# Three stages of a two-layer transformer in one block: rooms handed over by waits, late keys behind queries, value products in pieces, last turn put forward

### What does this kernel compute?

```python
x = _layernorm(x + attn0(x))       # 32 query heads, 8 key heads of 64, rotary, causal
x = _layernorm(x + ffn0(x))        # hadamard mix, up and gate (256 -> 1024), silu, mix, down

def attn1(x):                      # 16 heads of 16
    q, k, v = split(x @ w_attn, 3)
    att = einsum('bhqd,bhkd->bhqk', q, k) / sqrt(16)
    att = softmax(where(causal, att, -inf))
    return merge(einsum('bhqk,bhkd->bhqd', att, v)) @ w_proj
x = _layernorm(x + attn1(x))

def ffn1(x):                       # 8 experts of 128, top 2, and a shared one of 512
    combine = top2_weights(softmax(x @ w_gate))
    act = silu_and_mul(einsum('th,ehf->etf', x, w_gate_up))
    routed = einsum('te,eth->th', combine, einsum('eti,eih->eth', act, w_down))
    return routed + silu_and_mul(x @ w_sh_gate_up) @ w_sh_down
x = _layernorm(x + ffn1(x))
```

### What does the change do?

The first attention loses only its widened identity and mask. The three later stages become functions that return five engine programs, and one block runs them one after the other, so engines no longer meet between them. Rooms that a later stage takes over are named outside, and explicit waits guard them. In the second attention:

- the second half of the new rows is turned as soon as all four tiles are normalized, and the rest of the keys of one pair is taken while VectorE waits for the root;
- of keys and queries only the first pair is projected ahead of the first scores; the second pair of queries comes after two heads' scores and the second pair of keys after the second head's turn; products use the rounded input first (BY_WEIGHT), and wait for its rest later;
- GpSimd makes the masked queries of the first group head by head, and those of the last two groups later;
- the mask is added by VectorE in the instruction that takes the maximum, as in the first attention (its line 597), which also writes negated scores back; the 32 mask matmuls go;
- the value products of a group are spread over three heads, with one more slot for turned probabilities;
- the last head's turn goes ahead of most of the output projection, and the spread ahead of its value products.

The second FFN keeps its work; it waits by BY_WEIGHT too and has its buffers in rooms that others left.

The diff, without lines that change only their indentation, cut to its core:

```diff
+BY_WEIGHT = [(0, 0), (1, 0), (0, 1)]
...
     dve.tensor_scalar(var[:, 2 * n:2 * n + 2], moments[:, 2 * n:2 * n + 2, 1], EPS, None, ALU.add).then_inc(var_ready, 1)
+    if meanwhile:
+        meanwhile()
     dve.wait_ge(rstd_ready, n + 1)
...
+terms_by_weight = [(s, m, kc) for s, m in BY_WEIGHT for kc in range(KC)]
...
-def project_keys(pe, n, pair):
+def project_keys(pe, n, pair, rest_ready=None):
     for g in (2 * pair, 2 * pair + 1):
-        for s, m, kc in terms_in:
+        for s, m, kc in terms_by_weight:
+            if rest_ready and m and kc == 0:
+                pe.wait_ge(*rest_ready)
             mm = pe.matmul(by_group(key_bank[n][pair])[:, g % 2, :], w_key(s, kc, g), x_t[m][:, kc, n * HALF:(n + 1) * HALF],
-                           start=(s, m, kc) == terms_in[0], stop=(s, m, kc) == terms_in[-1])
+                           start=(s, m, kc) == terms_by_weight[0], stop=(s, m, kc) == terms_by_weight[-1])
...
+xs_room = sb("xs_room", [P, KEYS[0] + KEYS[1]])
+gated_room = sb("gated_room", [P, 2 * T])
+raw_room = sb("raw_room", [P, A1_COLS])
+with ExitStack() as room:
+    hidden0 = [sb(f"f0_hidden{n}", [P, MT, T], F32R, room) for n in range(2)]
+with ExitStack() as room:
+    w2_late = [sb(f"w2_late{n}", [P, W2_LATE, D], F32R, room) for n in range(2)]
+    w2_raw = sb("w2_raw", [P, W2_RING, W2_STEP, D], at=room)
+sb("hidden_room", [P, 2, MT, T])
+normed1 = sem("a1_normed")
+product_ready0, out_done0, normed0 = sem("f0_product_ready"), sem("f0_out_done"), sem("f0_normed")
+new_turned, new_rounded, new_ready = sem("new_turned"), sem("new_rounded"), sem("new_ready")
...
-        pe.wait_ge(new_ready, 1)
+        pe.wait_ge(new_rounded, 1)
         for pair in range(PAIRS):
-            project_keys(pe, 0, pair)
+            project_keys(pe, 0, pair, (new_ready, 1))
         project_values(pe, 0)
...
         for n in range(2):
-            norm_rows(dve, n, x_all, add, sums, 2 * n, stats_done, var_ready, rstd_ready, normed0)
+            norm_rows(dve, n, x_all, add, sums, 2 * n, stats_done, var_ready, rstd_ready, normed0,
+                      (lambda: rest_keys(dve, 0, 0)) if n else None)
...
+        rest_w2(0)
+        rest_w2(1)
         for n in range(2):
-            for step in range(n * W2_EARLY // 2, (n + 1) * W2_EARLY // 2):
-                rest_w2(step)
             root(pool, n, var_ready, rstd_ready)
-    w2_late = [sb(f"w2_late{n}", [P, W2_LATE, D], F32R) for n in range(2)]
-    with ExitStack() as st:
+            pool.wait_ge(own_dve, 4 + 2 * n)
+            rest_w2(2 + n)
...
+    w_o = gated_room[:].rearrange("p (g d) -> p g d", g=G1)
+    own_mask_rows = mask_rows
+    TURNED = 2 * MT * D // PROBS1 + 1
+    most_turned = down[:].rearrange("p n c d -> p (n c d)")[:, 0:(TURNED - 1) * PROBS1].rearrange("p (h t) -> p h t", h=TURNED - 1)
+    more_turned = xs_room
+    def probs_t(h, lo, hi):
+        h %= TURNED
+        return most_turned[:, h, lo:hi] if h < TURNED - 1 else more_turned[:, lo:hi]
...
+    AHEAD, SPREAD_AFTER = 3, (7, 11, 14)
...
+    probs = raw_room[:, 0:AHEAD * PROBS1].rearrange("p (n k) -> p n k", n=AHEAD)
...
+    o_t = x_all[:].rearrange("p t d -> p (t d)").rearrange("p (g t) -> p g t", g=G1)
...
-    query_bank = (x_bank, xo_bank)
+    query_bank = (xo_bank, key_bank[1][0])
...
+        sp.dma_start(own_mask_rows[:, KEYS[-1] - PAIR:], c_own_mask).then_inc(own_mask_in, 16)
+        sp.wait_ge(product_ready0, MT)
+        sp.dma_start(w_o, w_o1).then_inc(wo_in, 16)
+        sp.wait_ge(out_done0, 2)
         for n in range(W2_EARLY, W2_STEPS):
...
                 w2_rest_in[n % W2_RING], 16)
-    @block.tensor
-    def _(pe):
-        turn_half(pe, x_bank, 1).then_inc(x_turned, 1)
+    def tensor(pe):
+        pe.wait_ge(normed0, TT)
+        turn_half(pe, x_bank, 1).then_inc(new_turned, 1)
+        pe.wait_ge(own_dve, 6)
...
                                   x_own[:, s, kc * P:(kc + 1) * P], ident[:])
-        mm.then_inc(x_turned, 1)
+        mm.then_inc(own_turned, 1)
         def project_queries(pair):
             for g in (2 * pair, 2 * pair + 1):
-                for s, m, kc in terms_in:
+                for s, m, kc in terms_by_weight:
+                    if m and kc == 0:
+                        pe.wait_ge(own_ready, 1)
                     mm = pe.matmul(by_group(query_bank[pair])[:, g % 2, :], w_query(s, kc, g), xo_t[m][:, kc, :],
-                                   start=(s, m, kc) == terms_in[0], stop=(s, m, kc) == terms_in[-1])
+                                   start=(s, m, kc) == terms_by_weight[0], stop=(s, m, kc) == terms_by_weight[-1])
             mm.then_inc(queries_done, 1)
-        for pair in range(PAIRS):
-            pe.wait_ge(x_t_ready, pair + 1)
-            project_keys(pe, 1, pair)
-            pe.wait_ge(x_t_ready, 2)
-            project_queries(pair)
+        pe.wait_ge(new_rounded, 2)
+        project_keys(pe, 1, 0, (new_ready, 2))
+        pe.wait_ge(own_ready, 1)
+        project_queries(0)
         project_values(pe, 1)
...
         def score(h):
             g = h // HPG
-            pe.wait_ge(q_ready, g + 1)
+            pe.wait_ge(q_ready, h + 1 if g == 0 else HPG + g)
             pe.wait_ge(k_ready, PAIRS + g // 2 + 1)
-            pe.wait_ge(q_joined, PAIRS)
             for s in range(OWN):
...
                 for m in range(2):
-                    pe.matmul(dst[:, 0:KEYS[s]], q_t[:, h, s * P:(s + 1) * P], k_t[m][:, g, 0:KEYS[s]],
-                              start=(m == 0), stop=False)
-                pe.matmul(dst[:, KEYS[s] - PAIR:KEYS[s]], ident16[:], own_mask16[:],
-                          start=False, stop=True).then_inc(scored, 1)
+                    mm = pe.matmul(dst[:, 0:KEYS[s]], q_t[:, h, s * P:(s + 1) * P], k_t[m][:, g, 0:KEYS[s]],
+                                   start=(m == 0), stop=(m == 1))
+                mm.then_inc(scored, 1)
         def turn(h):
...
             pe.wait_ge(widened, g + 1)
+            if g == 0:
+                pe.wait_ge(k_ready, 2 * PAIRS)
             after(pe, spread_ready, g)
...
             mm.then_inc(spread_out, 1)
-        def pv(g):
+        def pv(g, tiles=range(TT)):
...
                     pe.wait_ge(taken[c], HPG * (g + 1))
+                if g == 0:
+                    pe.wait_ge(q_joined, PAIRS)
                 after(pe, o_ready, g)
-                for kt in range(TT):
+            for kt in tiles:
                 for j in range(HPG):
                     mm = pe.matmul(pv_bank[j * ROWS1:(j + 1) * ROWS1, FIRST_OWN[kt] * P:TO], v[:, kt, g * HPG + j, :],
-                                   probs_t[:, (g * HPG + j) % TURNED, TURN1_AT[kt]:TURN1_AT[kt] + (OWN - FIRST_OWN[kt]) * P],
+                                   probs_t(g * HPG + j, TURN1_AT[kt], TURN1_AT[kt] + (OWN - FIRST_OWN[kt]) * P),
                                    start=(kt == 0), stop=(kt == TT - 1))
+            if kt == TT - 1:
                 mm.then_inc(pv_done, 1)
         score(0)
         score(1)
-        for h in range(H1):
+        pe.wait_ge(k_ready, PAIRS + 1)
+        project_queries(1)
+        for h in range(H1 - 1):
             if h + 2 < H1:
                 score(h + 2)
-            if h % HPG == 1 and h > 1:
-                pv(h // HPG - 1)
-            if h < H1 - 1:
+            if h % HPG == 2 and h > HPG:
+                pv(h // HPG - 1, range(2, TT))
             turn(h)
-        if h % HPG == 1 and h > 1:
+            if h == 1:
+                project_keys(pe, 1, 1)
+            if h % HPG < 2 and h > 1:
+                pv(h // HPG - 1, range(h % HPG, h % HPG + 1))
+            if h in SPREAD_AFTER:
                 spread_rinv(h // HPG - 1)
...
         pe.wait_ge(exped, (H1 - 1) * OWN)
-        for s in range(OWN):
-            put_out(s, range(G1 - 1))
+        put_out(0, range(2))
         turn(H1 - 1)
+        put_out(0, range(2, 3))
+        put_out(1, range(1))
+        spread_rinv(G1 - 1)
+        put_out(1, range(1, 2))
         pv(G1 - 1)
-        spread_rinv(G1 - 1)
+        put_out(1, range(2, 3))
         for s in range(OWN):
...
         keep_clock(pe, misc, 14)
...
+        act.wait_ge(new_turned, 2)
+        act.copy(half_of(x_t[0], 1), by_half(x_bank)).then_inc(new_rounded, 1)
+        act.wait_ge(own_turned, 1)
+        act.copy(xo_t[0][:].rearrange("p k t -> p (k t)"), xo_bank[:]).then_inc(own_rounded, 1)
...
                 act.activation(probs[:, h % AHEAD, PROB1_AT[s]:PROB1_AT[s] + KEYS[s]],
-                               s_bank[(h % 2) * OWN + s][:, 0:KEYS[s]], ACT.Exp, bias=nmax[:, h % AHEAD, s:s + 1],
+                               s_bank[(h % 2) * OWN + s][:, 0:KEYS[s]], ACT.Exp, bias=nmax[:, h % AHEAD, s:s + 1], scale=-1.0,
                                accum_out=rowsum[:, h, s:s + 1]).then_inc(exped, 1)
...
-            if g == 0:
-                act.wait_ge(q_ready, G1)
+            act.wait_ge(q_ready, HPG + g)
             act.copy(q_s[:, g, :], misc[:, 0:TO]).then_inc(spread_ready, 1)
         act.wait_ge(padded, 1)
```

(166 more changed lines are left out.)

872 lines of the change are left out of this document (385 added, 487 removed).

### What did one profiled run look like?

How to read it: one execution, slowest core, us unless ns; L and a number is a source line. 1 busy time by engine, 2 the same in 40 slices (tenths; PEclk the granted TensorE clock), 3 DMA queues, 4 the chain that set the end, 5 groups by cost and what they waited for, 6 DMA issues and landing times. The chain is left out here.

```text
span 363.2 us, 6952 instructions; the slowest of 8 cores (358.9 to 363.2 us)
## 1 busy us (share of the span) xinstructions
PE 328.4 (90%) x2258; PEld 274.9 (76%) x2258; DVE 238.0 (66%) x704; ACT 209.5 (58%) x548; POOL 164.3 (45%) x207
## 2 busy tenths in 40 slices
PE   0759999999999999999999998999868999887993
PEld 0649888796988879698788786878868777656993
DVE  1666889798888979888651143564375777433885
ACT  2075888889787888969771103655233788611430
POOL 0654345268676766744020100178842984400431
PEclk9987999999999999999999999999998999999999
DMA  7308920111010000100000001203305031000000
GB/s 183 106 0 239 312 67 13 30 44 31 2 29 2 6 27 1 32 2 29 4 0 2 1 0 49 98 0 117 115 2 174 1 117 60 2 0 2 1 3 29
DMA packets 6515, 17.51 MB, mean 48 GB/s; under 512 B 1488, under 2 KB 2128, under 8 KB 6096
## 3 DMA queue, kind: packets, MB, share of 16 engines
q1 hardware_dynamic: 6480, 17.07, 15.2%
HBM read 16.81 MB, written 0.26 MB: 47 GB/s over the span
## 5 line engine op out<-in xcount | busy, mean ns | idle before, releaser
L514 ACT ACTIVATE a_probs<-bank,a_nmax 128x256 f32<-128x256 f32 (+3 forms) x128 | 66.8, 530 | 11.8 <-DVE a_nmax L597 9.5
L597 DVE CUSTOM_DVE_ANT_0 bank<-bank,mask_rows 128x256 f32<-128x256 f32 (+3 forms) x128 | 60.8, 509 | 11.5 <-PE bank L353 11.3
L353 PE MATMUL bank<-a_k_t,a_q_t 128*128 128x256 f32 (+2 forms) x256 | 62.6, 353 | 2.5 <-DVE a_q_t L627 1.3
L318 PE MATMUL bank<-a_w_qkv,x_t 128*128 128x384 f32 x192 | 42.8, 363 | 10.3 <-DVE a_w_qkv L635 8.8
L522 ACT COPY a_probs_t<-bank 128x512 f32<-128x512 f32 x64 | 36.6, 588 | 25.9 <-PE bank L369 25.5
L369 PE MATMUL bank<-ident,a_probs 128*128 128x128 f32 x320 | 50.0, 276 | 0.0
L318 PEld LDWEIGHTS bank<-a_w_qkv,x_t 128*128 128x128 f32 x192 | 35.2, 204 | 12.1 <-issue 9.4
L353 PEld LDWEIGHTS bank<-a_k_t,a_q_t 128*128 128x128 f32 x256 | 39.5, 194 | 5.0 <-issue 2.6
L369 PEld LDWEIGHTS bank<-ident,a_probs 128*128 128x128 f32 x320 | 39.2, 142 | 4.9 <-ACT a_probs L514 1.3
L716 POOL TENSOR_TENSOR a_qk<-a_q_cos,a_q_sin 128x320 f32<-128x320 f32 x32 | 27.9, 872 | 32.3 <-DVE a_q_sin L589 32.0
L389 PE MATMUL bank<-a_probs_t,a_v 128*64 128x512 f32 (+3 forms) x256 | 38.0, 439 | 0.8 <-ACT a_spread L526 0.7
(11 more groups left out here) (161 smaller groups left out, 642.4 us busy)
## 6 DMA issues: line engine op xcount, KB each, us to landing
a_w_raw<-in_w_qkv SPq DMA_DIRECT2D x8, 384.0 KB, 5.5
a_w_raw<-in_w_experts SPq DMA_DIRECT2D x5, 512.0 KB, 3.4
a_ug_raw<-in_w_ug SPq DMA_DIRECT2D x8, 256.0 KB, 2.9
a_w_out<-in_w_o SPq DMA_DIRECT2D x1, 2048.0 KB, 14.6
f_a_raw<-in_w_experts SPq DMA_DIRECT2D x4, 512.0 KB, 4.2
down<-in_w_dp SPq DMA_DIRECT2D x1, 1024.0 KB, 8.3
f_a_raw<-in_w_qk SPq DMA_DIRECT2D x1, 1024.0 KB, 6.4
a_o_t<-in_x_cols SPq DMA_DIRECT2D x1, 512.0 KB, 4.8
```

Source lines behind the costliest of these rows:

```text
L318: mm = pe.matmul(project_bank(i, t)[:, 0:COLS], x_t[s][:, kc, t * P:(t + 1) * P], w_qkv[m][:, i % RING, kc, :], start=(s, m, kc) == (*TERM ...
L353: mm = pe.matmul(s_bank[c][:, col:col + wide], q_t[:, h, t * P:(t + 1) * P], k_t[m][:, 0:wide], start=(m == 0 and (t, col) == tiles[0]), s ...
L514: e = act.activation(probs[:, h % 2, PROB_AT[t]:PROB_AT[t] + w], s_bank[c][:, col:col + w], ACT.Exp, bias=nmax[:, h % 2, s:s + 1], scale=- ...
L597: m = dve.tensor_tensor_reduce(at, at, mask_rows[:, T - (t + 1) * P:], -1.0, -MASKED, ALU.add, ALU.min, nmax[:, h % 2, s:s + 1])
```

### How long did it take before?

| | before |
|---|---|
| median of 3 runs | 365.91 us |
| the profiled execution's own time | 365.05 us |
| its span (slowest core) | 363.2 us |
| busy over the span | PE 90%, DVE 66%, ACT 58%, POOL 45% |
| busy in 266 to 272 us | PE 4.59 of 6 us |
| busy in 272 to 278 us | PE 4.88 of 6 us, granted clock 0.72 |
| busy in 284 to 314 us (the heads) | PE 29.80, DVE 22.55, ACT 24.88 of 30 us |
| busy in 314 to 326 us | PE 9.18 of 12 us |

### What was expected?

The prediction took TensorE to bound the second attention's heads and the chain of hand-overs to bound what lies around them. Its terms, 1.5 + 0.5 + 2 + 3.5 + 0.7 = 8.2 us, gave 357.7 us, range 354.5 to 362.5.

### What happened to the run time?

New time over old: 0.9722, so faster.

The changed kernel takes 355.71 us (median) where the kernel before takes 365.70 us: ratio 0.9722, 95% interval 0.9682 to 0.9761. The change is faster by 2.8%. The profiled execution took 355.09 us; the spans of its cores are 349.6 to 353.3 us, those of before 358.9 to 363.2 us.

A forecast was written before the change was run, and what follows sets the result against it.

The forecast's parts named there:

- nothing else lay on the path: Whole kernel: beyond the summed terms of 8.2 us, nothing else lies on the path that sets the end.
- The start of the second attention: Start of second attention: turning at once and starting on the rounded part wins back about 1.5 us.
- The late pairs: Second attention: first score some 4 us earlier, mostly no gain, since the second keys and queries only move into the heads.
- The heads: Second attention's heads: dropping 32 mask matmuls gives 3 us, less 1 us for the longer chain from score to exponential.
- VectorE as the bound, the way to slower: Heads: VectorE, 4.4 us more and late keys and queries, becomes the bound; gaps cost clock; 367 us; slower by over 2% 0.03.
- The end: End of second attention: output projection of three groups put behind the last turn and in waits, about 3.5 us off the path.
- The start of the second FFN: Second FFN: starts on four matmuls before the rest is there, without a meeting, winning 0.7 us of 1.49.
- The clock: Start of second attention: a shorter gap may keep the clock, up to about 1 us more, 0.5 us in the sum.

### Why was the prediction right, and where its steps missed?

The prediction said 357.7 us, faster by 2.2%; measured were 355.71 us and 2.8%, inside its range. Its sum was 8.2 us, the traces show 10.0 us from the first sum of the first FFN to the end. Step by step:

**The largest single thing was not in the sum.** Before the change, GpSimd began a subtraction of 2.34 us just as VectorE began to normalize the first two tiles, and VectorE's two instructions took 2.74 us; the changed kernel makes GpSimd wait, and they take 0.73 us. The turn of these rows and all behind it come 2.0 us earlier. With GpSimd's order put back alone the second turn came 3.0 us later and the end 2.4 us later; the kernel took 357.08 us instead of 355.26 us (ratio 0.981, interval 0.9738 to 0.9883, against 0.9722: the times alone don't settle it). The prediction had no term for GpSimd's new order, and said that nothing else lay on the path. The trace before had it: the same pair of instructions took 2.74 us for the first two tiles and 0.73 us for the next two.

**The start of the second attention, 1.5 us predicted without the clock: 2.1 us.** With both pairs of keys and queries left ahead of the scores, as before, the first score comes 2.1 us earlier beyond those 2.0 us that the normalization gives (4.1 us in all). About half of it is the meeting of the engines, a wait of 1.01 us that is gone.

**The late pairs: "mostly no gain" held.** They make the first score come 1.5 us earlier and the heads 2.0 us longer. With both pairs put ahead again the end came 0.5 us earlier and the kernel took 354.26 us against 355.26 us, so this part of the change costs a little.

**The heads, 2 us predicted: right in the end, for half a reason.** With equal work ahead of them the heads became 2.3 us shorter. But the prediction took TensorE for the bound, because it was busy 29.80 of 30 us (the trace has 29.52 us in that window), and put all of it on the 32 mask matmuls. Taking these away alone, in the kernel before, shortened the heads by 0.8 us and the time by nothing that can be measured (ratio 0.9993, interval 0.9954 to 1.0032). In the changed kernel, putting them back costs 2.9 us in the heads, and putting the value products back in one run costs 1.1 us there. Before, ScalarE stood idle for 5.7 us of the heads, and 4.4 us of that were three waits of 1.4 to 1.5 us for transposes, each behind a run of 32 value products on TensorE. The change takes the runs apart and puts 24 more matmuls into the heads, and there TensorE is busy 31.19 of 31.30 us. That a matmul less is worth its time only there is what these two runs show; which of the two, the pieces or the added matmuls, makes it so was not tested, and the gains don't add up to the 2.3 us.

**VectorE as the bound, the way to slower, didn't come.** Its accumulator reads took 4.5 us, the predicted 4.4, in an engine with 7 us to spare.

**The end, 3.5 us predicted: 3.1 us in the trace and 3.4 us in time** when its order alone is put back. But before and after differ there by only 2.1 us, because pieces of the third group's products and its spread moved behind the start of the last exponentials, which makes the stretch 1 us longer.

**The start of the second FFN, 0.7 us predicted: 0.97 us.**

**The clock, 0.5 us predicted for one place, was worth 1.5 us.** Seven of eight cores had lost it once before the change, in one of three places, and none does after: twenty-four matmuls in the second FFN took 4.37 us on a core that had lost it and 3.06 us on one that had not. The one core that kept it until TensorE's work was done ended 1.5 us ahead of the median.

That the sum came so near is in part luck: the unpriced 2.0 us of GpSimd aside, the rest came to 8.0 us, where a net 2.1 us instead of 3.5 us at the end was made up by the clock and the start of the second attention.

**The main cause** is thus three parts of like size: handing over without a meeting, with GpSimd out of VectorE's way (3.6 us up to the second turn; with the three stages in three blocks again that turn is 3.6 us later, and the end 5.0 us, a lower clock included), the end's order (3.1 us, of which 1 us is given back by what moved there) and the heads (2.3 us, of which late pairs give back 2.0 for 1.5 us at the start). The rest is the clock, the keys' earlier start and the first FFN products' earlier start.

### What carries over to other kernels?

Look for an instruction whose time differs from that of its like, and at what GpSimd began just before it: moving that instruction behind the critical pair can be worth more than moving the critical work. A meeting of all engines costs what the slowest has left to do there, so without it off-path work can be put where it hurts nobody. A busy share of 98% of TensorE doesn't make a matmul less worth its time: look whether the next engine waits behind long runs on it, and take the work away alone, once, before counting on it.

### What did the runs show of the hardware?

Two VectorE tensor_scalar instructions of 128x256 (fp32, SBUF to SBUF) took 0.73 us alone, 2.74 to 2.89 us when a GpSimd tensor_tensor of 2.34 us ran beside them, and 1.32 us beside a GpSimd memset of 0.95 us: the one that GpSimd met finished only behind GpSimd's instruction. The wait stands in the trace as VectorE's busy time, not as idle time. VectorE's instructions that read PSUM showed nothing of the kind: of the fifteen maxima of 128x512 in the changed kernel (core 5) that lay wholly beside GpSimd's instructions or clear of them, the thirteen beside took 698 to 732 ns, the two clear of them 698 and 731 ns. The Trainium skill, "SBUF — State Buffer", section "Who interferes with whom", says that VectorE's two-port modes, which tensor_scalar can enter, and GpSimd take one shared pair of ports in turn, for a whole instruction, and that who issues first blocks the other. The trace agrees on the whole instruction: the pair of 0.73 us became as long as GpSimd's 2.34 us and what was left of itself. It doesn't show the order as the page has it: with GpSimd's order put back, VectorE's first instruction started 0.02 us ahead of GpSimd's by the trace (259.58 and 259.60 us on core 0), and it was VectorE's that waited.
